# Between the slots and the attention: two stages' steps interleaved across engines, PSUM banks released one by one

**Profiler page.** The page is one execution under the profiler, slowest core; times in us unless marked ns, Lnnn a source line. Parts: engine busy times, 40 slices in busy tenths (PEclk is TensorE's granted clock), DMA queues, the critical chain, the costliest instruction groups (busy, mean ns, idle before and its releaser), DMA issues.

```text
span 805.3 us, 16804 instructions
## 1 busy us (share of the span) xinstructions
PE 648.0 (80%) x5346; PEld 448.6 (56%) x5346; DVE 532.9 (66%) x1480; ACT 469.0 (58%) x1248; POOL 417.6 (52%) x385
## 2 busy tenths in 40 slices
PE   1588776776748668999989999988999999999950
PEld 0344464773325335555655565554566799998940
DVE  6989963826685878788888888845555443333328
ACT  2543303581637668999988998974342365565530
POOL 4884100661377759988767777745000054554430
PEclk9889976555968969999999999998999999999985
DMA  8143000000014797438646630002000022222229
GB/s 279 38 111 106 21 27 0 1 0 3 17 37 143 223 205 156 70 58 120 87 67 88 87 53 2 3 1 105 1 0 1 21 69 75 67 69 66 75 84 269
DMA packets 77798, 58.56 MB, mean 73 GB/s; under 512 B 6688, under 2 KB 73760, under 8 KB 77472
## 3 DMA queue, kind: packets, MB, share of 16 engines
q1 hardware_dynamic: 73312, 48.69, 27.3%
q0 software_dynamic: 4416, 8.99, 3.6%
HBM read 34.82 MB, written 22.83 MB: 72 GB/s over the span
## 4 chain that ended last, share of the span: by engine, by line
PE 28%; DVE 27%; issue 13%; DMA 13%; ACT 10%; POOL 7%; SPq 1%; POOLq 0%; ACTq 0%; DVEq 0%
DMA y_by_choice<-BIG,DSTI 10%; DVE PS L1581 5%; PE PS L893 4%; PE PS L856 3%; PE PS L857 3%; POOL SM L554 2%; DVE NM L1583 2%; PE PS L626 2%; ACT SM L1094 2%; DVE ACC L1677 2%; POOL x_sorted L526 2%; PE PS L582 2%; PE PS L803 2%; PE PS L793 2%; ACT BIG L1022 2%
## 5 line engine op out<-in xcount | busy, mean ns | idle before, releaser
L1094 ACT ACTIVATE SM<-PS,NM 128x128 f32<-128x128 f32 x512 | 156.0, 382 | 26.4 <-DVE NM L1583 24.4
L573 POOL DMA_INDIRECT y_by_choice<-BIG,DSTI x72 | 69.0, 959 | 154.7 <-DVE BIG L1671 147.6
L554 POOL TENSOR_TENSOR SM<-SM,M 128x512 f32<-128x512 f32 x86 | 109.6, 1277 | 36.8 <-ACT SM L1102 31.0
L1581 DVE COPY_PREDICATED PS<-M,PS 128x512 f32<-128x512 uint32 x120 | 82.8, 690 | 29.4 <-PE PS L793 28.9
L1164 ACT ACTIVATE BIG<-PS,CO 128x256 f32<-128x256 f32 x144 | 63.7, 473 | 55.9 <-PE PS L914 55.9
L1583 DVE TENSOR_REDUCE NM<-PS 128x4 f32<-128x512 f32 x128 | 88.4, 691 | 4.4
L458 POOL TENSOR_TENSOR RS<-VE,MH 128x8 f32<-128x8 f32 (+1 forms) x25 | 41.1, 1650 | 95.5 <-DVE VE L1202 70.8
L803 PE MATMUL PS<-M,SM 128*128 128x128 f32 x512 | 86.4, 293 | 0.1
L526 POOL DMA_INDIRECT x_sorted<-BIG,PJI x64 | 64.8, 1012 | 39.9 <-DVE PJI L1518 23.4
L1102 ACT COPY SM<-PS 128x512 f32<-128x512 f32 x128 | 79.1, 618 | 2.2 <-PE PS L803 1.2
L922 PE MATMUL PS<-BIG 128*128 128x128 f32 x576 | 70.8, 276 | 1.1 <-DVE BIG L1671 1.0
(11 more groups left out here) (290 smaller groups left out, 1320.9 us busy)
## 6 DMA issues: line engine op xcount, KB each, us to landing
x_sorted<-SM SPq DMA_DIRECT2D x7, 715.0 KB, 5.1
BIG<-x_sorted SPq DMA_DIRECT2D x37, 130.0 KB
BIG<-y_by_choice SPq DMA_DIRECT2D x16, 256.0 KB, 5.2
BIG<-k_parts SPq DMA_DIRECT2D x28, 144.0 KB
q_parts<-SM SPq DMA_DIRECT2D x8, 384.0 KB, 3.2
k_parts<-R SPq DMA_DIRECT2D x8, 384.0 KB, 3.4
BIG<-q_parts SPq DMA_DIRECT2D x32, 96.0 KB
BIG<-k_parts SPq DMA_DIRECT2D x32, 96.0 KB
```

Source lines behind the costliest of these rows:

```text
L554: nc.gpsimd.tensor_tensor(PC4[i % R3], PT4[i % R3], m2["maskcur"].unsqueeze(1).broadcast_to([P, HQ, P]), ALU.mult).then_inc(pc_ready, 1)
L573: pool.indirect_dma_start(y_dram, bass.IndirectOffsetOnAxis(ap=DSTI[:, t:t + 1], axis=0), YB[t], None).then_inc(y_sent[t], 16)
L1094: last = A(P4[i % R3][:, h, :], PSQ[i % 2][:, h, P:2 * P], ACT.Exp, bias=NM[:, i % 2, h:h + 1])
L1581: st(V.copy_predicated(cur, maskp, NGT if first else prev))
```

**Old kernel.**

| what | before |
|---|---|
| time, median of 3 runs | 810.14 us |
| the profiled execution's own time | 807.04 us |
| its span in the profile | 805.3 us |
| busy: PE, DVE, ACT, POOL | 648.0, 532.9, 469.0, 417.6 us |
| x1's first norm on ACT begins | 149.77 us |
| positions ready | 197.98 us |
| attention's first mask step on DVE begins | 285.54 us |
| mean granted PE clock of the execution | 0.893 |

**Reference program.**

```python
xn = _layernorm(x)                                   # x is x1 here
# attention branch, input xn
h = rmsnorm(xn, w_rms_mix)
g, v, d = linear(h, Wg, bg), linear(h, Wv, bv), linear(h, Wd, bd)
x_scan = sigmoid(g) * tanh(v)
a = 0.001 + 0.998 * sigmoid(d)
x2 = xn + scan(a, x_scan)                            # h_t = a_t h_(t-1) + x_scan_t over the tokens
qkv = linear(rmsnorm(x2, w_rms_attn), Wqkv)
x3 = x2 + sliding_attn(qkv)                          # 16 heads of 8 channels, window 128
...
# expert branch, input xn
logits = layernorm(xn) @ router_w.T + router_b       # 8 experts, the best two
probs = softmax(logits); topw, topi = top_k(probs, 2)
out = sum over the two of topw * expert(xn)
```

**Change tried.** The serial parts are interleaved in every engine's list. A scan group starts as soon as its two halves of a quarter are transposed; routing is done between the scans; the projection of group g follows scan group g+4. The tiles of the scan move to free places in BIG and SM2, so that scans and splits don't share memory. Three banks (3, 4, 5) hold one scan group's inputs and each is released by itself, and q, k and v have one bank each (0, 1, 2), released one by one; before, both had two sets of three banks, released together. For quarters 2 and 3 of x1, DVE does the first norm in place of ACT. The cast of the middle bf16 part (16 of 128x512) moves from DVE to ACT. 40 instead of 48 rows of the sort are sent before the attention, one per two steps in it. The two loads of q and k that come first wait for less. The eight loads of the experts' first weights go with pairs 8 to 15 of the attention, not 6 to 13. One of the meetings is gone.

```diff
-        tg_t = [SM[:, 2048 + 512 * i:2560 + 512 * i] for i in range(2)]
-        tv_t = [SM[:, 3072 + 512 * i:3584 + 512 * i] for i in range(2)]
-        ta_t = [R2[:, 512 * i:512 * i + 512] for i in range(2)]
-        hh_t = [R2[:, 1024 + 512 * i:1536 + 512 * i] for i in range(2)]
+        gru_t = ([BIG[:, 8256 + GW * k:8256 + GW * k + GW] for k in range(3)]
+                 + [BIG[:, 14600 + GW * k:14600 + GW * k + GW] for k in range(3)] + [SM2[:, GW * k:GW * k + GW] for k in range(2)])
+        tg_t, tv_t, ta_t, hh_t = gru_t[0:2], gru_t[2:4], gru_t[4:6], gru_t[6:8]
         alphaT_ready, alphaTs_ready, o_ready, x1_ready = sem("alphaT_ready"), sem("alphaTs_ready"), sem("o_ready"), sem("x1_ready")
...
-        EARLY_ROWS = 48
+        EARLY_ROWS = 40
+        NFILL = (XTILES + FN - 1) // FN
...
                 if g == NG - 2:
 
-                    sp.wait_ge(x3T_ready, NG // 2)
+                    sp.wait_ge(hT_used, NG)
                     load_pair(0)
                 if g == NG - 1:
-                    sp.wait_ge(x3T_ready, NG)
+                    sp.wait_ge(x3T_ready, 3)
                     load_pair(1)
...
+            sp.wait_ge(x3T_ready, NG)
             for i in range(2, NT // 2):
                 load_pair(i)
-                if 6 <= i < 6 + E:
-                    e = i - 6
+                if i >= NT // 2 - E:
+                    e = i - NT // 2 + E
                     if e == 0:
                         sp.wait_ge(xs_ready, 16 * NT * TOP)
...
                     fill(n)
-            for of, q in ROOTS[8:17]:
+            for of, q in ROOTS[8:16]:
                 root(of, q)
 
-            pool.wait_ge(rstd_ready, root_no("x1n", 3))
-            for q in range(4):
-                pool.wait_ge(xn_quarter, 4 + q + 1)
+            def expert_rows(q):
+                if q < 2:
+                    pool.wait_ge(xn_quarter, 4 + q + 1)
+                else:
+                    pool.wait_ge(xn_late, q - 1)
                 nc.gpsimd.tensor_tensor(XL[:, quarter(q), 0:C], XN[:, quarter(q), 0:C],
                                         RS[:, quarter(q)].unsqueeze(2).broadcast_to([P, QT, C]), ALU.mult).then_inc(xl_ready, 1)
+
+            pool.wait_ge(x1_ready, NG)
+            pool.wait_ge(rstd_ready, root_no("x1n", 2))
+            expert_rows(0)
+            root("x1n", 3)
+            expert_rows(1)
+            expert_rows(2)
+            pool.wait_ge(rstd_ready, root_no("x1n", 3))
+            expert_rows(3)
+            root("x2", 0)
 
             pool.wait_ge(ft_out, 16 * NFILL)
             pool.wait_ge(pos_ready, 1)
@@ -526,13 +538,13 @@
                 pool.indirect_dma_start(xs_dram, bass.IndirectOffsetOnAxis(ap=PJI[:, n // TOP, n % TOP:n % TOP + 1], axis=0),
                                         XL[:, n // TOP, :], None).then_inc(xs_ready, 16)
 
-            for q in range(4):
-                for n in range(5 * q, 5 * q + 5):
+            for q in range(1, 4):
+                for n in range(6 * (q - 1), 6 * q):
                     sort_row(n)
                 root("x2", q)
-            for n in range(20, EARLY_ROWS):
+            for n in range(18, EARLY_ROWS):
                 sort_row(n)
-            meet(pool, 4)
+            meet(pool, 3)
 
             def v_difference(c):
                 if c >= 2:
...
+            def scan_inputs(g):
+                pe.wait_ge(xrT_copied, g + 1)
+                for j, w, free in ((2, "Wd", decay_ready), (0, "Wg", gate_ready), (1, "Wv", value_ready)):
+                    if g >= 1:
+                        pe.wait_ge(free, g)
+                    mm(bank[3 + j], m2[w], XRT[:, g * GW:(g + 1) * GW], start=True, stop=True).then_inc(gvd_ready, 1)
+
...
+            def project(g):
+                pe.wait_ge(x3Ts_ready, g + 1)
+                if g == 0:
+                    pe.wait_ge(pos_ready, 1)
+                if g >= 1:
+                    pe.wait_ge(q_rest, g)
+                mm(bank[0], m2["Wqkv"][:, 0:P], x3T[g % 2], start=True, stop=True).then_inc(qkv_ready, 1)
+                if g >= 1:
+                    pe.wait_ge(k_rest, g)
+                mm(bank[1], m2["Wqkv"][:, P:2 * P], x3T[g % 2], start=True, stop=True).then_inc(qkv_ready, 1)
+                if g >= 1:
+                    pe.wait_ge(v_copied, g)
+                for t in range(TG):
+                    last = mm(bank4[2][:, t, :], x3T[g % 2][:, t * P:(t + 1) * P], m2["Wqkv"][:, 2 * P:3 * P],
+                              start=True, stop=True)
+                last.then_inc(qkv_ready, 1)
...
+            x1_turn(0)
+            x1_turn(1)
+            route(0)
+            route(1)
+            scan_inputs(0)
+            x1_turn(2)
+            x1_turn(3)
+            route(2)
+            route(3)
+            scan_inputs(1)
+            scan_turn(0)
+            x1_turn(4)
+            x1_turn(5)
+            route(4)
+            route(5)
+            scan_inputs(2)
+            scan_turn(1)
+            x1_turn(6)
+            x1_turn(7)
+            route(6)
+            route(7)
+            scan_inputs(3)
+            scan_turn(2)
+            row_counts()
+            scan_turn(3)
             x2_turn(0)
+            scan_inputs(4)
+            project(0)
+            x2_turn(1)
+            scan_turn(4)
+            scan_inputs(5)
+            project(1)
...
+            x2_turn(7)
+            project(7)
...
+            def scan_gates(g):
+                r = g % 2
+                if g == 0:
+                    act.wait_ge(ft_out, 16 * NFILL)
+                if g >= 2:
+                    act.wait_ge(scan_ready, g - 1)
+                act.wait_ge(gvd_ready, 3 * g + 1)
+                A(ta_t[r], bank[5], ACT.Tanh, scale=0.5, bias=cst[:, 1:2]).then_inc(decay_ready, 1)
+                act.wait_ge(gvd_ready, 3 * g + 2)
+                A(tg_t[r], bank[3], ACT.Tanh, scale=0.5, bias=cst[:, 0:1]).then_inc(gate_ready, 1)
+                act.wait_ge(gvd_ready, 3 * g + 3)
+                A(tv_t[r], bank[4], ACT.Tanh, bias=co["bv"]).then_inc(value_ready, 1)
+                act.wait_ge(decay_ready, g + 1)
+                A(ta_t[r], ta_t[r], ACT.Identity, bias=cst[:, 13:14], scale=0.499).then_inc(decay_used, 1)
 
...
+            def middle_parts(g):
+                act.wait_ge(q_rest, g + 1)
+                nc.scalar.copy(part[g % 2][1], rest[0]).then_inc(q_mid, 1)
+                act.wait_ge(k_rest, g + 1)
+                nc.scalar.copy(part2[g % 2][1], rest[1]).then_inc(k_mid, 1)
...
+            first_norm(0)
+            scale_x1(0)
+            first_norm(1)
+            turned_x1(0)
+            turned_x1(1)
+            scale_x1(1)
+            turned_x1(2)
+            turned_x1(3)
+            scan_gates(0)
+            scale_x1(2)
+            scan_gates(1)
+            turned_x1(4)
+            turned_x1(5)
+            scale_x1(3)
+            scan_gates(2)
+            turned_x1(6)
+            turned_x1(7)
+            scan_gates(3)
+            scale_x2(0)
+            scale_x2(1)
+            turned_x2(0)
+            act.wait_ge(gap_ready, 1)
+            A(G12[:, 1, :], G12[:, 1, :], ACT.Exp).then_inc(gap_exp, 1)
+            scan_gates(4)
+            high_parts(0)
+            turned_x2(1)
+            middle_parts(0)
+            scale_x2(2)
+            scan_gates(5)
+            high_parts(1)
+            scale_x2(3)
+            turned_x2(2)
+            middle_parts(1)
...
+            turned_x2(7)
+            middle_parts(6)
+            high_parts(7)
+            middle_parts(7)
...
+                    elif q >= 2:
+                        for t in range(q * QT, (q + 1) * QT):
+                            last = V.tensor_scalar(XN[:, t, 0:C], src[:, t, 0:C], MV[:, t, 0:1], RS1[:, t:t + 1],
+                                                   ALU.subtract, ALU.mult)
+                        last.then_inc(xn_late, 1)
...
+            def rests(g):
+                for hi, src, scale, parts, r, done, split in ((q_hi, bank[0], DH ** -0.5, part[g % 2], rest[0], q_rest, q_split),
+                                                             (k_hi, bank[1], 1.0, part2[g % 2], rest[1], k_rest, k_split)):
                     dve.wait_ge(hi, g + 1)
                     if g >= 1:
                         dve.wait_ge(split, g)
-                    st(V.scalar_tensor_tensor(out=r, in0=src, scalar=scale, in1=parts[0], op0=ALU.mult, op1=ALU.subtract))
-                    st.wait()
-                    st(V.tensor_copy(parts[1], r))
-                    st.wait()
+                    V.scalar_tensor_tensor(out=r, in0=src, scalar=scale, in1=parts[0], op0=ALU.mult,
+                                           op1=ALU.subtract).then_inc(done, 1)
+
+            def low_parts(g):
+                for mid, parts, r, split in ((q_mid, part[g % 2], rest[0], q_split), (k_mid, part2[g % 2], rest[1], k_split)):
+                    dve.wait_ge(mid, g + 1)
                     V.tensor_tensor(parts[2], r, parts[1], ALU.subtract).then_inc(split, 1)
+
```

(177 more changed lines are left out.)

214 lines of the change are left out of this document (74 added, 140 removed).

**Estimate beforehand.** POOL's (GpSimd's) list was taken to set the end of the 150 to 285 us stage. The attention starting about 14 us earlier, less 1 to 2 us given back, made about 12 to 13 us less: 798 us, range 789 to 808.

**Effect.** Faster: a run takes 1.2% less time than it did.

The changed kernel takes 799.72 us in the median of 4 runs (797.93 to 800.76), the kernel before 809.78 us (807.34 to 813.62, 4 runs). The ratio is 0.9878, with a 95% interval of 0.9837 to 0.992: about 10 us less. The profiled execution itself took 800.76 us beside 807.04 us before, so the two traces hold 6.3 us of the 10: a span of 798.9 us beside 805.3.

The account below looks back on a forecast made before the run.

Parts of the forecast that it names:

- the attention's earlier start: At the end of the 150 to 285 us stage: the attention was expected to start about 14 us earlier.
- what the attention gives back: In the attention: 8 late rows make POOL (GpSimd) busier over 16 more steps, giving back 1 to 2 us.
- no engine is full in this stage: 150 to 285 us: of 135 us PE is busy for 89, DVE 87, POOL 81, ACT 78; weaving should lift use.
- the 6.2 us taken off ACT: Ahead of the positions: ACT loses two quarters of x1's first norm, at 3.09 us each.
- the casts that DVE loses: 150 to 285 us: 16 casts of about 0.6 us go from DVE to ACT; both have about 80 us of work.
- The positions' delay: Before the sorted rows: positions come behind scan groups, router and counts, 5 to 8 us later.
- some 5 us earlier: Before the attention: POOL (GpSimd) ends some 5 us earlier with later positions, up to 12 if they keep their time.
- the 12 us of the sum: POOL's (GpSimd's) list before the attention: 8 fewer rows, 10 us, and one of four roots ahead of the rows, 2 us.
- the idling for a late root: POOL (GpSimd) before the attention: it no longer idles for a late root; no size given.
- GpSimd's list as what sets the attention's start: End of the stage: the engine with the longest list after its last release, POOL (GpSimd), at 1.26 us a row.
- The 5 us of waiting for the first pair's transfer: Start of the attention: loading the first q and k before the last splits takes off about 5 us of waiting.
- The experts' weights "change nothing": In the attention: the experts' weights move within idle DMA time and change nothing.

**Why the prediction was right, and where a step was off.**

The forecast was 798 us with 789 to 808, and faster at 0.80; the kernel takes 799.72 us beside 809.78, 10 us less where 12 to 13 were forecast. The direction and the main mechanism were right. Two terms of the sum were mis-sized, both to the same side: the attention's earlier start (14 us forecast, 10.75 measured) and what the attention gives back (1 to 2 us forecast, 5.3 measured). In the two traces these leave 5.4 us at the feed-forward's first product and 6.4 us at the end of the span, half of the forecast; the profiled executions' own times differ by 6.3 us, the medians of 4 runs by 10.1. That the number came out so near is in part luck.

**The main cause of the gain: projections inside the scans' waits.** The prediction said that no engine is full in this stage, that interleaving would raise the use, and that ACT and DVE would end near 265 to 270 us; the last split part on DVE, the end of the stage, came at 267.6 in place of 282.1. Shown by one run: with the eight projections put back behind the last scan group, and everything else of the change kept, the kernel took 812.96 us (1.0046 of the kernel before, 1.0008 to 1.0083), and the stage ended 9.6 us later. Eight projections in a block of their own took 36.9 us there, 4.6 us each. Four of them among the scans cost the scans hardly anything: the last scan group was added 1.9 us earlier without them, and 1.6 of this was there before the first projection. PE waited 15.0 us for the scans without them and 4.8 us with them. The Trainium skill, "Perfetto Trace Analysis", Optimization Strategy, says of kernels whose most contended engine changes over time that interleaving such regimes may improve performance; this case's trace agrees, with ACT's busy time over the same 30 us at 23.65 us interleaved and 10.89 us apart, and 799.72 us beside 812.96.

**The other parts are smaller, and don't add up to the gain, as each shifts what ends last.** With all scans behind the norms and the routing, as before, the kernel took 806.67 us and the stage ended 3.2 us later. With ACT doing all of x1's first norm it took 805.55 us and the stage ended 4.0 us later; the prediction counted the 6.2 us taken off ACT, of which about half had room in a wait of ACT for PE. It left out that DVE takes on 4.3 us by it, and put the casts that DVE loses at 0.6 us where they took 0.43 us in the median.

**The positions' delay was mis-sized, and another miss made up for it.** The prediction put the positions of the sorted rows 5 to 8 us later; they came 13.2 us later (211.2 beside 198.0 us). In the changed kernel three scan groups and a set of statistics come ahead of the choice of the best two on DVE, and a fourth scan and an addition ahead of the positions; with the scans behind the routing the positions were ready at 195.1 us. GpSimd's last early row still ended 4.7 us earlier than before, which the prediction had as "some 5 us earlier". The two agree by luck: from its first to its last early row GpSimd took 17.9 us less (65.5 us in place of 83.4), not the 12 us of the sum. The prediction named the idling for a late root without giving it a size; it was 11.85 us for the first root in the kernel before, and all such waits fell from 13.8 to 5.7 us.

**GpSimd's list as what sets the attention's start was half right.** In the kernel before it did not set it: GpSimd's first product waited 7.43 us for ACT after the last early row, and sending only 40 rows early in that kernel moved the product by 1.4 us, in an execution that was 1.2 us early before. After the weaving it is one of three things that end close together. Its last early row ended at 277.65 us and its first product waited another 1.42 us for ACT, which was late because eight register loads per engine, 5.98 us of DVE's idle time, now stand at the attention's head. The prediction had not seen them. In the kernel before, these loads stood between the scans and the projections and cost 4.41 us there, so that part of the stage's gain was only moved. The 5 us of waiting for the first pair's transfer did go, and the loads took their place: the stage ended 14.5 us earlier, the attention began 10.75 us earlier. But spreading these loads over the attention left the time at 799.51 us, as GpSimd and the pair's transfer are right behind: the first product came 0.4 us earlier. With 48 rows early in the changed kernel GpSimd alone held the first product until 285.67 us, and the kernel took 806.15 us.

**The late rows' cost was mis-sized.** The prediction gave 1 to 2 us back in the attention, from the share of busy time: 5.3 us were given back. Of these, 3.5 us fall between steps 32 and 48 of its 128, and sending 48 rows early brings that stretch back to 29.7 us from 33.2. A row with its issue costs 1.3 us, GpSimd's product 1.28 us, and the steps run at 1.86 us without rows: two products and a row are 3.8 us, and GpSimd's small subtraction adds some 0.25 us, against 3.7 us for two steps. With one row per two steps GpSimd is full, busy for 31.62 of the 33.2 us. Another 1.6 us goes between steps 48 and 96; the trace shows a wait of 1.6 us on PE's weight loads there that it puts down to no releaser. The changed kernel with 48 rows early has such a wait too (2.2 us) and the kernel before has none, so it goes with the changed kernel and not with the late rows; its cause stays open.

**The experts' weights "change nothing" was wrong as a reason.** The prediction took their move for idle DMA time. Their place counts through SP's order: with 40 early rows in the kernel before and the weights left with pairs 6 to 13, the kernel took 816.72 us beside 807.97, with 6.0 us of it lost at steps 48 to 56, where q and k's loads stood behind SP's wait for the sorted rows. The Trainium skill, "DMA: Bandwidth & Descriptors", Anatomy of one DMA — SWDGE (gpsimd) path, says that DMA engines don't wait on semaphores and any such wait happens on the issuing sequencer; the trace agrees, with the loads issued 0.4 us after the weights' and PE waiting 4.77 us for them. That the move to pairs 8 to 15 saves the changed kernel these 6.0 us is inferred; it was not run with the weights in their old place.

**What to carry to other kernels.**

Where a loop goes round three engines with waits in it, look for independent work of the next stage that fits the waits, and measure it by how much later the loop ends: here four projections of 4.6 us each, and less than 2 us. Deferring work of an engine to a later stage is paid at that stage's rate on that engine: compare its list per step with the step's time, not its share of busy time. Work that leaves a stage's path may come back at the head of the next: eight register loads did. Before moving a transfer with a wait in one engine's list, see which transfers stand behind it.

**What the runs showed of the hardware.**

Eight register loads from SBUF, with the register operations behind each, hold DVE for 5.98 us; the record of each load takes 306 ns in the median and 866 ns for the longest, and the later loads start about 0.61 us apart (271.19, 271.81 and 272.42 us on the chain of waits). The Trainium skill, "DMA: Bandwidth & Descriptors", Latency and other measured facts, gives a floor of about 600 ns for a `tensor_load`; the median record lies below it, and the distance from one load to the next is close to it.

An indirect DMA of 128 rows holds GpSimd for 0.96 us in the median of the 40 sent ahead of the attention and for 1.01 us in the median of the 24 sent in it (0.95 to 1.71 in all, changed kernel), with 0.30 us of issue between two early ones. A first norm of a quarter of x1 (8 instructions of 128x128 f32) takes DVE 2.13 us and ACT 3.18 us.
